# A decoder on one core: each sequence's layer-normed tokens turned into a PSUM bank of their own, and copied and used by sequence

### Which function is being tuned?

```python
x = _layernorm(x + _L0_attn_ref(x, ...), axis=-1)       # recurrent
x = _layernorm(x + _L0_xattn_ref(x, ctx_1024, ...), axis=-1)
x = _layernorm(x + _L0_ffn_ref(x, ...), axis=-1)        # mixture, top 1: router_logits = x @ Wr.T
x = _layernorm(x + _L1_attn_ref(x, ...), axis=-1)       # sparse attention: qkv = x @ W_attn
x = _layernorm(x + _L1_xattn_ref(x, ctx_1024, ctx_1024, ...), axis=-1)  # cross attention: Q = x @ Wq.T
x = _layernorm(x + _L1_ffn_ref(x, ...), axis=-1)        # mixture, top 2: softmax(x @ Wr + br)
```

### What does the change do?

The two sequences go to different banks, by a table with one entry for each of the five norms; the first entry keeps one bank and one copy, with its counter raised by two. In the other four each sequence signals when it is turned, is copied by an instruction of 256 columns, and signals again. TensorE waits for a sequence's copy just before the matmuls that read it. The router of the first mixture, that of the second and two projections (query of the sparse attention, first query of the cross attention) wait by sequence; the last two are cut into two matmuls of 256 columns.

```diff
+        XT_BANKS = ((0, 0), (0, 7), (0, 2), (0, 2), (0, 2))
...
-            def turn_x(it, n, layers, wait=True):
-                for seq in range(GROUP):
-
-                    pe.wait_ge(layer_done, it * (LAYERS * GROUP) + (layers - 1) * GROUP + seq + 1)
-                    last = turn_seq(X, 0, seq)
-                last.then_inc(xT_ps, 1)
-                if wait:
-                    pe.wait_ge(xT_ready, it * 5 + n)
+            def turn_x(it, n):
+                for seq in range(GROUP):
+                    pe.wait_ge(layer_done, it * (LAYERS * GROUP) + (n - 1) * GROUP + seq + 1)
+                    turn_seq(X, XT_BANKS[n - 1][seq], seq).then_inc(xT_ps, 1)
+
+            def turned_x_read(it, n, seq=GROUP - 1):
+                pe.wait_ge(xT_ready, (it * LAYERS + n - 1) * GROUP + seq + 1)
...
             def mixture_top1(it):
-                turn_x(it, 2, 2, wait=False)
+                turn_x(it, 2)
                 keys_read(it, 7, 0)
                 project_k(0, 2, 1)
-                pe.wait_ge(xT_ready, it * 5 + 2)
+                turned_x_read(it, 2, 0)
                 keys_read(it, 0, 0)
                 for t in range(TT):
+                    if t == QT:
+                        turned_x_read(it, 2, 1)
...
             def sparse_attention(it):
-                turn_x(it, 3, 3, wait=False)
+                turn_x(it, 3)
                 values_read(it, 1, 1)
                 project_v(3, 6, 0)
-                pe.wait_ge(xT_ready, it * 5 + 3)
                 keys_read(it, 4, 1)
                 values_read(it, 3, 0)
-                pe.matmul(bank(1), wattn[:, 0:D], XT[:, :], start=True, stop=True).then_inc(qkv_ps, 1)
+                turned_x_read(it, 3, 0)
+                pe.matmul(ps[:, 1, 0:SEQ], wattn[:, 0:D], XT[:, 0:SEQ], start=True, stop=True)
+                turned_x_read(it, 3, 1)
+                pe.matmul(ps[:, 1, SEQ:TOK], wattn[:, 0:D], XT[:, SEQ:TOK], start=True, stop=True).then_inc(qkv_ps, 1)
...
             def cross_attention(it, more_groups=True):
-                turn_x(it, 4, 4, wait=False)
+                turn_x(it, 4)
                 project_v(2, 3, 1)
-                pe.wait_ge(xT_ready, it * 5 + 4)
...
                 values_read(it, 2, 0)
-                project_q(it, 0, 7)
+                for seq in range(GROUP):
+                    turned_x_read(it, 4, seq)
+                    r = slice(seq * SEQ, (seq + 1) * SEQ)
+                    last = pe.matmul(ps[:, 7, r], xwT[:, 0, 0, :], XT[:, r], start=True, stop=True)
+                last.then_inc(q_ps, 1)
...
             def mixture_top2(it, more=True):
-                turn_x(it, 5, 5)
+                turn_x(it, 5)
                 for t in range(TT):
+                    if t % QT == 0:
+                        turned_x_read(it, 5, t // QT)
                     last = pe.matmul(ps[:, 1, t * E:(t + 1) * E], XT[:, t * P:(t + 1) * P], wr1[:, :],
                                      start=True, stop=True)
...
             def x_turned(it, n):
-                act.wait_ge(xT_ps, it * 5 + n)
-                copy(XT[:, :], bank(0)).then_inc(xT_ready, 1)
+                for seq in range(GROUP):
+                    act.wait_ge(xT_ps, (it * LAYERS + n - 1) * GROUP + seq + 1)
+                    r = slice(seq * SEQ, (seq + 1) * SEQ)
+                    copy(XT[:, r], ps[:, XT_BANKS[n - 1][seq], r]).then_inc(xT_ready, 1)
```

More of the change, by code:

```diff
@@ L604, in memory @@
                     project_k(6, 1 + seq, seq)
-                turn_x(it, 1, 1, wait=False)
+                turn_x(it, 1)
                 for seq in range(GROUP):
@@ L660, in memory @@
                 own_logits(1)
-                pe.wait_ge(xT_ready, it * 5 + 1)
+                turned_x_read(it, 1)
                 token_major(7, XT, gwT[:, :]).then_inc(gate_ps, 1)
@@ L1175, in memory @@
                     last.then_inc(ssq_ready, 1)
-                act.wait_ge(xT_ps, it * 5 + 1)
+                act.wait_ge(xT_ps, it * (LAYERS * GROUP) + GROUP)
                 act.activation(OT[:, :], bank(0), ACT.Identity, scale=col(R_NORMW)).then_inc(xw_ready, 1)
-                copy(XT[:, :], bank(0)).then_inc(xT_ready, 1)
+                copy(XT[:, :], bank(0)).then_inc(xT_ready, GROUP)
                 act.wait_ge(qp_ps, it + 1)
@@ L1803, in mixture_top1 @@
                 last.then_inc(onehot_ready, 1)
-                dve.wait_ge(xT_ready, it * 5 + 2)
+                dve.wait_ge(xT_ready, (it * LAYERS + 2) * GROUP)
                 for e in range(E):
@@ L1863, in two_heads @@
                         mask_head(hh + 2, 1)
-                dve.wait_ge(xT_ready, it * 5 + 3)
+                dve.wait_ge(xT_ready, (it * LAYERS + 3) * GROUP)
                 for b in range(GROUP):
```

### What does the profiler show before the change?

The page is one execution under the profiler, slowest core; times in us unless marked ns, Lnnn a source line. Parts: engine busy times, 40 slices in busy tenths (PEclk is TensorE's granted clock), DMA queues, the critical chain, the costliest instruction groups (busy, mean ns, idle before and its releaser), DMA issues.

```text
span 1233.4 us, 23840 instructions
## 1 busy us (share of the span) xinstructions
PE 1089.9 (88%) x8477; PEld 723.5 (59%) x8477; DVE 745.7 (60%) x2028; ACT 705.1 (57%) x1913; POOL 174.8 (14%) x290
## 2 busy tenths in 40 slices
PE   3789998998899998999798999899879999899957
PEld 2564685554766477455586458455557647745546
DVE  5542575888644266788854238588874416667861
ACT  3361495765545077777555238677645507777724
POOL 4320120012120022011202012001112002200000
PEclk9799999999899999999899999999989999999978
DMA  7400000000000000000000000000000000000000
GB/s 228 124 1 1 1 0 8 4 18 2 1 11 1 0 1 1 10 19 1 2 1 11 1 1 0 1 10 18 2 1 10 1 1 1 0 1 2 1 1 9
DMA packets 21061, 15.59 MB, mean 13 GB/s; under 512 B 871, under 2 KB 18644, under 8 KB 20956
## 3 DMA queue, kind: packets, MB, share of 16 engines
q1 hardware_dynamic: 20956, 14.24, 3.9%
HBM read 13.18 MB, written 1.05 MB: 12 GB/s over the span
## 4 chain that ended last, share of the span: by engine, by line
PE 49%; issue 33%; DVE 7%; ACT 5%; POOL 3%; POOLq 1%; DVEq 1%; SPq 1%; DMA 0%; ACTq 0%
PE ps L718 9%; PE ps L908 5%; PE ps L791 4%; PE ps L872 4%; PE ps L756 3%; PE ps L750 3%; PE ps L890 3%; PE ps L811 2%; PE ps L799 2%; POOL rstd L1442 2%; PE ps L747 2%; DVE nmax L1910 1%; PE ps L619 1%; PE ps L731 1%; ACT arena L1276 1%
## 5 line engine op out<-in xcount | busy, mean ns | idle before, releaser
L1082 ACT ACTIVATE arena<-ps 128x512 f32<-128x512 f32 (+2 forms) x336 | 170.3, 535 | 135.3 <-PE ps L890 77.1
L1910 DVE TENSOR_REDUCE nmax<-ps 128x1 f32<-128x512 f32 x256 | 164.0, 684 | 26.5 <-PE ps L872 26.5
L1276 ACT ACTIVATE arena<-ps,nmax 128x512 f32<-128x512 f32 x256 | 173.5, 685 | 6.4 <-DVE nmax L1910 4.8
L1915 DVE COPY arena<-ps 128x512 f32<-128x512 f32 x128 | 88.1, 689 | 67.3 <-PE ps L890 66.9
L890 PEld LDWEIGHTS ps<-ident,arena 64*128 64x128 f32 x2048 | 76.5, 138 | 85.5 <-issue 51.6
L718 PE MATMUL ps<-big,w1a 128*128 128x512 f32 x256 | 117.3, 604 | 0.0
L890 PE MATMUL ps<-ident,arena 64*128 64x64 f32 x2048 | 92.4, 228 | 15.2 <-ACT arena L1276 6.7
L1245 ACT ACTIVATE arena<-ps,snm 128x136 f32<-128x136 f32 x256 | 91.8, 375 | 5.6 <-DVE snm L1840 5.6
L1440 POOL TENSOR_TENSOR vare<-mv,eps_ln 128x2 f32<-128x2 f32 x64 | 13.5, 211 | 481.3 <-DVE mv L1577 480.9
L718 PEld LDWEIGHTS ps<-big,w1a 128*128 128x128 f32 x256 | 46.3, 189 | 57.5 <-issue 56.5
L791 PE MATMUL ps<-kT,arena 128*128 128x136 f32 x512 | 77.2, 279 | 0.0
(11 more groups left out here) (349 smaller groups left out, 2124.2 us busy)
## 6 DMA issues: line engine op xcount, KB each, us to landing
ctx<-in_ctx_dram SPq DMA_DIRECT2D x4, 512.0 KB, 4.0
w1a<-in_L_ffn_W_dram SPq DMA_DIRECT2D x1, 2048.0 KB, 9.5
w1b<-in_L_ffn_W_dram SPq DMA_DIRECT2D x1, 2048.0 KB, 12.1
w2b<-in_L_ffn_W_dram SPq DMA_DIRECT2D x8, 256.0 KB, 6.8
X<-in_x_dram SPq DMA_DIRECT2D x4, 256.0 KB, 2.8
out_dram<-Y SPq DMA_DIRECT2D x4, 256.0 KB, 2.5
arena<-in_L_xattn_Wq_dram SPq DMA_DIRECT2D x1, 512.0 KB
arena<-in_L_xattn_Wk_dram SPq DMA_DIRECT2D x1, 512.0 KB
```

Source lines behind the costliest of these rows:

```text
L1082: return act.activation(dst, src, ACT.Copy)
L1276: act.activation(cprob[:, 2 * (t % 2) + h, :], bank(2 * (t % 2) + h), ACT.Exp, bias=nmax[:, s:s + 1], accum_out=rsum[:, j % 2, s:s + 1]).t ...
L1910: dve.tensor_reduce(nmax[:, s:s + 1], bank(s % 4), AX.X, ALU.max, negate=True)\
L1915: dve.tensor_copy(cprobT[:, 2 * (t % 2), :], bank(4)).then_inc(cT_even, 1)
```

### What were the times without the change?

| | before |
|---|---|
| median of 3 runs | 1232.18 us (1231.9 to 1232.82) |
| the profiled execution's own time | 1235.17 us |
| its span | 1233.4 us |
| mean granted TensorE clock | 0.972 of full speed |
| TensorE matmul busy | 1089.9 us (88% of the span) |
| VectorE busy | 745.7 us (60%) |
| ScalarE busy | 705.1 us (57%) |
| chain that ended last | PE 49%, issue 33%, DVE 7%, ACT 5%, POOL 3% |

### What happened to the run time?

About level: a run takes 0.39% less time than it did.

| | before | after |
|---|---|---|
| median of 7 runs | 1232.18 us (1230.51 to 1234.78) | 1228.02 us (1225.71 to 1228.62) |
| ratio, 95% interval | | 0.9961 (0.9949 to 0.9974) |
| the profiled execution's own time | 1235.17 us | 1228.05 us |
| span | 1233.4 us | 1226.3 us |
| mean granted TensorE clock | 0.972 | 0.973 |

The ratio is a gain of 4.8 us (3.2 to 6.3). It is worked out over all the runs and is not the quotient of the two medians, which are 4.2 us apart. The profiled spans differ by 7.1 us; behind the experiments that difference is taken apart by stage.

The account below looks back on a forecast made before the run. The prediction valued each norm by TensorE's wait for the copy of the turned tokens, counting only the second mixture: 1232.2 - 2.8, about 1229.4 us, range 1227.6 to 1231.9, with chance 0.52 for faster by over 0.2%.

Parts of the forecast that it names:

- Where the gain lies: Before the second mixture TensorE has nothing else to do; the router's first half would run over the second sequence's copy.
- Its size: Second mixture: router ends near 313.8 instead of 314.5, 0.7 us with VectorE idle for the result; four iterations make 2.8 us.
- The first mixture, called worth about nothing: A key projection from 92.18 to 93.20 runs past the copy's end; about nothing expected, 0.1 us gain or loss.
- The two attentions: Sparse attention's query projection waits for context values, cross attention's value projection outlasts both copies; 0.1 us gain or loss each.
- The way to the other side: Second copy and split projections each lengthen three covered stages by 0.3 us, 12 times, 3.6 us; about 1233.0 us.

### Why the prediction named the right place and sized it too small

The main cause of the measured gain of 4.8 us (ratio 0.9961, 0.9949 to 0.9974) is the router of the second mixture. It used to wait for one copy of both sequences' turned tokens; now it starts on the first sequence's while the second's are copied, and VectorE gets the router's result 1.05 us sooner in each of four iterations, 4.2 us. The prediction had put the whole gain at 2.8 us, with a range from 0.3 to 4.6; by the ratio the gain lies just beyond it, while the median of 1228.02 us lies within. With this norm alone split the kernel took 1229.68 us, ratio 0.9969 to the kernel before, a gain of 3.8 us; with the three other norms alone it took 1231.40 us, ratio 0.9993, a gain of 0.9 us.

Point by point:

- **Where the gain lies: right.** The prediction said that TensorE has nothing to do but wait before the second mixture, and that the first half of the router would run over the second copy. When the router was made to wait for both copies, the time from the norm to its result went from 4.13 to 4.97 us; before the change it was 5.19. So about 0.84 of 1.05 us are the early use and 0.21 the shorter last copy.
- **Its size: the step that failed.** The prediction let the first half of the router start when the turn's matmul row ended (0.69 us after it began) and took 0.7 us from each iteration, 2.8 in all. It measured 1.05, or 4.2. The router's stationary operand is the turned tile, so it is its weight load that waits, and the weight loader's idle time was 1.09 us where the matmul row's was 0.69: the turn's matmul row is still shown for 0.40 us after the loader is free. After the change the router's loads began 0.27 us after the second turn did (310.81 after 310.54), beside the turn's own matmul row and with no wait; before it they began 1.38 us after the turn (312.65 after 311.27). That is 1.11 us earlier, of which 0.05 go to the eight loads taking 1.83 us instead of 1.78. The Trainium skill says in "Perfetto Trace Analysis", section "Tensor Engine Instruction (MATMUL, LD_WEIGHTS)", that a matmul's end in the trace is estimated from its size and that TensorE can pull weight loads ahead of matmuls in flight; the loads at 310.81 under a matmul row from 310.54 to 311.23 agree with it.
- **The first mixture, called worth about nothing: wrong by 0.21 us an iteration.** The prediction held that a key projection, shown from 92.18 to 93.20, outlasted the copy, which ended at 93.12. The same misreading: the router's weight load had idled 0.80 us until the copy. After the change it idled 0.58, and the router's result came 4.06 us after the norm instead of 4.27, 0.8 us over the four iterations. With the second mixture's norm as before and the rest changed it stayed at 4.06; with only the second mixture's changed it was back at 4.27.
- **The two attentions: right in size.** The prediction expected about nothing, 0.1 us each way, as other work covers the wait. They got about 0.04 and 0.07 us shorter an iteration. The sparse attention's first projection still started (144.27) after the copy of context values (143.57 to 144.17), and the cross attention's after a value projection. In the cross attention the cover had been thin: in the kernel before, the loads for the first query projection started at 195.16, 0.04 us after the copy's end (194.52 and 0.60 us long); after, they started 0.21 us behind the second copy's end (194.45 and 194.24).
- **The way to the other side did not come.** It was that the extra copies and the split projections would lengthen each of the three covered stages by 0.3 us, 3.6 us in all. ScalarE was busy 2.0 us longer in all (705.1 to 707.1), and none of these stages became longer.
- **The bank of its own does nothing at the second mixture's norm.** With both sequences in one bank, the second turned only when the first was copied, the result came after 4.13 us too and the kernel took 1228.30 us, ratio 0.9959 (0.9943 to 0.9974). With two banks it took 1229.68 us, and the two intervals overlap. The first copy ends at 309.40 and the second turn can't start before VectorE's norm lets it, at 309.55. Nor did the first copy run beside the second turn in any of the other three places of the kernel after: before the cross attention it was over (192.97) before the second turn began (193.39), and before the first mixture and the sparse attention, where the turns follow each other at once, ScalarE was at another instruction and started 0.1 to 0.2 us after the second turn's row had ended (92.12 after 91.93 in the first mixture). Whether one bank would have cost anything there was not tried: the second turn would have to wait for the first copy. The Trainium skill says in "PSUM — Partial Sum Buffer", section "PSUM bank collisions raise a hardware error", that two engines at the same bank and the same group of 32 partitions at once collide, even on different columns; no run here shows it.

The sum of the four steady amounts is 5.5 us, within the measured interval (3.2 to 6.3). The profiled spans are 7.1 us apart. Of the rest 0.4 us was there before the first of the changed norms was reached, and 0.5 us is the net of two shifts, -1.72 and +1.19 us, in a stage that holds none of the changed places. In its second iteration the granted clock averaged 0.94 before and 1.00 after, and the other way round in its third.

The remaining 0.6 us lies behind the second router. From its norm to the next group's, the kernel gained 1.68 us in the first iteration, 0.72 in the second and 1.03 in the third, where the clock averaged 0.89, 0.91 and 0.92 before and 0.92, 0.90 and 0.91 after. So the first iteration, where the clock was higher after than before, gained most. With this norm alone split the clock was as before in all three (0.89, 0.91, 0.92), and they gained 1.06, 0.96 and 1.08, near the 1.05 of the router. The clock goes with the excess of the first iteration; why the second gained only 0.72 and the third 1.03, both at a clock 0.01 lower, and what moved the clock, was not isolated. From the last norm to the end of the kernel the gain was 1.43 us, but this stretch varies as much without the change: with this norm left as before and the other three split it was 1.1 us shorter than in the kernel before, at a clock of 0.80 beside 0.76.

### What carries over to other kernels?

When a matmul's stationary operand is what arrives late, read the wait from the weight-load rows: in the second mixture the matmul rows showed 0.40 us less idle time than the loader had, and in the first mixture they showed none where the loader idled 0.80 us. Splitting a copy pays where the consumer can work on the first part during the copy of the second and the engine has nothing else in between; where it has other work queued, the gain shrinks to the shorter first copy or to nothing. A second buffer pays only where the producer would otherwise wait for it: in the second mixture it would not, and a single bank gave the same 4.13 us.

### What did the runs show of the hardware?

- A copy of 512 columns took 0.592 us on ScalarE and one of 256 columns 0.383 us (means over the copies into `XT`): half the columns, 65% of the time. Two of 256 back to back showed 0.65 us, so splitting the copy cost about 0.06 us where they followed each other.
- A float32 projection of 512 columns shows 1.10 us as one and 0.67 us for its first half; in the cross attention four half-size instructions showed 1.03 us where two whole ones showed 1.08, so cutting the moving operand in two cost TensorE nothing visible, the added weight loads (0.19 us each) lying under the matmuls.
- In the stretch behind the cross attention, where TensorE had idled 4.04 us for the norm, the granted clock averaged 0.53 over 309.37 to 320.00 in the kernel before: the lower of its two levels (1.2 of 2.4 GHz) for nearly all of it. The eight router matmuls there (clock 0.50 from 312.65 to 314.56) showed 1.87 us against 1.06 us in the first mixture, where the clock was 1.00.
- The same idle time did not always cost the same: after 4.03 us of it in the kernel after, the clock averaged 0.68 over the 10.66 us from that norm, and from the router's result to the next group's norm the kernel took 39.95 us, against 40.57 us before.
